# Causal attention by units of two heads and two query tiles, with masks copied into PSUM

## What was changed

The work is cut into 16 units: unit u is head pair u % 8 and token half u // 8, so the first eight units have query tiles 0 and 1 (128 and 256 keys), the last eight tiles 2 and 3 (384 and 512 keys). Keys and values of all pairs are kept. For a query tile the scores of the pair's two heads go to two banks, one product behind the other. The mask is no longer a product: VectorE (first tile of a unit) and ScalarE (second tile) copy zeros and the diagonal mask into the score bank over all keys beforehand, and the scores are accumulated onto it. All copies of transposed probabilities go to ScalarE, value copies to VectorE, and the weighing of a unit's first tile to GpSimd. `probs` and `pT` have one buffer each (`u % 1`). Each engine runs a fixed order per step n in which neighbouring units interleave. The layer norm ahead of the stage works in two halves.

```diff
-        diag_in, diag = mem.sb("diag_in", [P, P]), mem.sb("diag", [P, P], BF16)
...
+        qT, kT = mem.sb("qT", [P, 2, TWO]), mem.sb("kT", [P, PAIRS, T])
+        val = mem.sb("val", [P, PAIRS, TILES, P])
+        probs = [mem.sb(f"probs{i}", [P, 1, 2, (3 + i) * P]) for i in range(2)]
+        pT = mem.sb("pT", [P, 1, 2, 7, P])
+        top, bias = mem.sb("top", [P, 2, 2, 2]), mem.sb("bias", [P, 2, 2, 2])
...
+        ps = [mem.bank(f"b{k}") for k in range(8)]
+        QUERY, KEY, VALUE = ps[0], ps[1], ps[1]
+        SCORE = ((ps[4], ps[5]), (ps[6], ps[7]))
+        TURN = ((ps[0], ps[1]), (ps[2], ps[3]))
+        MIX, OUT = ps[3], ps[2]
...
+        exists = lambda u: 0 <= u < UNITS
+        pair_of, half_of = lambda u: u % PAIRS, lambda u: u // PAIRS
+        tile_of = lambda u, i: 2 * half_of(u) + i
+        tokens_of = lambda u: slice(half_of(u) * TWO, half_of(u) * TWO + TWO)
+        rows = lambda h: slice(DH * h, DH * h + DH)
+
+        turns_of = lambda u, i: u + 1 if i else u + 1 - PAIRS
...
-            sp.dma_start(diag_in[:], ins["c_diag"]).then_inc(const_in, 16)
+            sp.dma_start(mask[:, T - P:T], ins["c_diag"]).then_inc(mask_in, 16)
...
+            def query(u):
+                if not exists(u):
+                    return
+                pe.wait_ge(xn_ready, half_of(u) + 1)
+                if 1 <= u < 11:
+                    pe.wait_ge(q_out, u)
+                elif u >= 11:
+                    pe.wait_ge(pT_out[0][0], u - 10)
+                pe.matmul(QUERY[:, 0:TWO], w_q[:, pair_of(u), :], xn[:, tokens_of(u)], start=True, stop=True).then_inc(q_done, 1)
...
+            def key(u):
+                if not exists(u):
+                    return
+                pe.wait_ge(xn_ready, half_of(u) + 1)
+                if 1 <= u < 3:
+                    pe.wait_ge(k_out, u)
+                elif u >= 3:
+                    pe.wait_ge(v_out, u - 2)
+                pe.matmul(KEY[:, 0:TWO], w_k[:, pair_of(u), :], xn[:, tokens_of(u)], start=True, stop=True).then_inc(k_done, 1)
...
+            def value(u):
+                if not exists(u):
+                    return
+                pe.wait_ge(xn_ready, half_of(u) + 1)
+                if u < 9:
+                    pe.wait_ge(k_out, u + 3)
+                else:
+                    pe.wait_ge(pT_out[0][1], u - 8)
+                for i in range(2):
+                    t = tile_of(u, i)
+                    mm = pe.matmul(VALUE[:, i * P:(i + 1) * P], xn[:, t * P:(t + 1) * P], w_v[:, pair_of(u), :],
+                                    start=True, stop=True, skip_group_check=True)
                 mm.then_inc(v_done, 1)
...
+            def score(u, i):
+                if not exists(u):
+                    return
+                t = tile_of(u, i)
+                pe.wait_ge(q_out, u + 1)
+                pe.wait_ge(k_out, u + 1)
+                for h in range(2):
+                    pe.wait_ge(masked[i][h], u + 1)
+                keys = (t + 1) * P
+                for h in range(2):
+                    mm = pe.matmul(SCORE[i][h][:, 0:keys], qT[rows(h), u % 2, i * P:(i + 1) * P], kT[rows(h), pair_of(u), 0:keys],
+                                    start=False, stop=True, skip_group_check=True)
+                mm.then_inc(scored[i], 1)
+
+            def turn(u, i, h):
+
+                if not exists(u) or (i == 0 and half_of(u) == 0):
+                    return
+                tiles = (0, 1) if half_of(u) == 0 else (i,)
+                for k in tiles:
+                    pe.wait_ge(weighed[k][h], u + 1)
+                if i == 1:
+                    if h == 0:
+                        if u < 1:
+                            pe.wait_ge(xn_ready, 1)
+                        elif u < 3:
+                            pe.wait_ge(pT_out[1][0], u)
+                        else:
+                            pe.wait_ge(added, u - 2)
+                    elif h == 1:
+                        if u < 1:
+                            pe.wait_ge(xn_ready, 2)
+                        else:
+                            pe.wait_ge(oT_out, u)
+                else:
+                    if h == 0:
+                        if u < 14:
+                            pe.wait_ge(q_out, u + 3)
+                        else:
+                            pe.wait_ge(pT_out[0][0], u - 8)
+                    elif h == 1:
+                        if u < 13:
+                            pe.wait_ge(k_out, u + 4)
+                        else:
+                            pe.wait_ge(v_out, u + 1)
+                done = 0
+                for k in tiles:
+                    for j in range(tile_of(u, k) + 1):
+                        tp = pe.transpose(TURN[i][h][:, done * P:(done + 1) * P],
+                                           probs[k][:, u % 1, h, j * P:(j + 1) * P], shared.ident[:])
+                        done += 1
+                tp.then_inc(p_turned[i][h], 1)
...
+            def mix(u):
+                if not exists(u):
+                    return
+                keys = tile_of(u, 1)
+                pe.wait_ge(v_out, u + 1)
+                for h in range(2):
+                    pe.wait_ge(pT_out[1][h], turns_of(u, 1))
+                    if half_of(u):
+                        pe.wait_ge(pT_out[0][h], turns_of(u, 0))
+                for j in range(keys + 1):
                     for h in range(2):
-                        half = slice(DH * h, DH * h + DH)
-                        mm = pe.matmul(out_ps[half, j * P:T], val[:, p % 2, j, half], pT[:, h, j, j * P:T],
-                                       start=(j == 0), stop=(j == TILES - 1), skip_group_check=True)
+                        v = val[:, pair_of(u), j, rows(h)]
+                        if j < keys:
+                            mm = pe.matmul(MIX[rows(h), 0:TWO], v, pT[:, u % 1, h, j:j + keys + 1:keys, :],
+                                            start=(j == 0), stop=False, skip_group_check=True)
+                        else:
+                            mm = pe.matmul(MIX[rows(h), P:TWO], v, pT[:, u % 1, h, 2 * keys, :],
+                                            start=False, stop=True, skip_group_check=True)
...
+            def project_out(u):
+                if not exists(u):
+                    return
+                pe.wait_ge(oT_out, u + 1)
+                if u < 14:
+                    pe.wait_ge(pT_out[1][0], u + 3)
                 else:
-                    pe.wait_ge(added, p)
-                pe.matmul(in_ps[:], w_o[:, p, :], oT[:], start=True, stop=True).then_inc(projected, 1)
+                    pe.wait_ge(added, u)
+                pe.matmul(OUT[:, 0:TWO], w_o[:, pair_of(u), :], oT[:, u % 2, :], start=True, stop=True).then_inc(projected, 1)
...
+            for bank in SCORE[1] + SCORE[0]:
+                for k in range(TILES):
+                    mm = pe.matmul(bank[:, k * P:(k + 1) * P], shared.identb[:], shared.identb[:], start=(k == 0), stop=True,
+                                   skip_group_check=True)
+                mm.then_inc(opened, 1)
...
+            for n in range(-6, UNITS):
+                score(n + 3, 1)
+                turn(n + 2, 0, 1)
+                turn(n + 2, 1, 1)
+                query(n + 5)
+                project_out(n)
+                value(n + 3)
+                mix(n + 2)
+                score(n + 4, 0)
+                key(n + 6)
+                turn(n + 3, 1, 0)
+                turn(n + 3, 0, 0)
...
+            def query_out(u):
+                if not exists(u):
+                    return
+                act.wait_ge(q_done, u + 1)
+                if u >= 2:
+                    for i in range(2):
+                        act.wait_ge(scored[i], u - 1)
+                act.copy(qT[:, u % 2, :], QUERY[:, 0:TWO]).then_inc(q_out, 1)
+
...
+            def preset(u, i, h):
+
+                if not exists(u):
+                    return
+                t = tile_of(u, i)
+                if i == 0:
+                    if u >= 1:
+                        dve.wait_ge(exped[0][h], u)
+                elif i == 1:
+                    if u >= 1:
+                        act.wait_ge(exped[1][h], u)
+                keys = (t + 1) * P
+                act.copy(SCORE[i][h][:, 0:keys], mask[:, T - keys:T]).then_inc(masked[i][h], 1)
+
+            def exponentials(u, i, h):
+                if not exists(u):
+                    return
+                keys = (tile_of(u, i) + 1) * P
+                act.wait_ge(biased[i], u + 1)
+                if u >= 2:
+                    act.wait_ge(inverted[i], u - 1)
+                last = u - 1
+                if last >= 0:
+                    k = i if half_of(last) else 1
+                    act.wait_ge(p_turned[k][h], turns_of(last, k))
+                act.activation(probs[i][:, u % 1, h, 0:keys], SCORE[i][h][:, 0:keys], ACT.Exp, bias=bias[:, u % 2, i, h:h + 1],
+                               scale=scale, accum_out=total[:, u % 2, i, h:h + 1]).then_inc(exped[i][h], 1)
+
```

(263 more changed lines are left out.)

115 lines of the change are left out of this document (17 added, 98 removed).

## The program it belongs to

```python
x = x + _L1_attn_ref(_layernorm(x, axis=-1), P_q, P_k, P_v, P_o)

def _L1_attn_ref(x, P_q, P_k, P_v, P_o):          # 16 heads of 64; m = 512 tokens
    Q = jnp.einsum('bmd,hdk->bhmk', x, P_q)
    Kt = jnp.einsum('bmd,hdk->bhmk', x, P_k)
    Vt = jnp.einsum('bmd,hdv->bhmv', x, P_v)
    logits = jnp.einsum('bhmk,bhnk->bhmn', Q, Kt) * scale
    logits = jnp.where(causal[None, None], logits, -inf)
    weights = jax.nn.softmax(logits, axis=-1)
    o = jnp.einsum('bhmn,bhnv->bhmv', weights, Vt)
    return jnp.einsum('bhmv,hdv->bmd', o, P_o)
```

## Baseline

| what | value |
|---|---|
| median of 3 runs | 754.37 us (751.87 to 770.07) |
| the profiled execution | 750.56 us, its slowest core's span 748.7 us |
| spans of the cores | 734.9 to 748.7 us |
| causal stage, core 2 | first transpose at 119.17 us, last addition from 277.24 to 277.93 us |
| granted TensorE clock, 125 to 157 us | 0.50 |
| granted clock, 157 to 174 / 174 to 208 / 208 to 259 us | 0.79 / 1.00 / 0.90 to 0.91 |
| ScalarE copy of 128x512 from PSUM | 0.60 us (x16) |
| VectorE maximum over 128x512 | 0.69 us (x16) |
| GpSimd tensor by tensor, 128x512, in the layers | 1.05 to 1.28 us |

### Profiler output for the unedited kernel

The page is one execution under the profiler, slowest core; times in us unless marked ns, Lnnn a source line. Parts: engine busy times, 40 slices in busy tenths (PEclk is TensorE's granted clock), DMA queues, the critical chain, the costliest instruction groups (busy, mean ns, idle before and its releaser), DMA issues. The chain is left out here.

```text
span 748.7 us, 21567 instructions; the slowest of 8 cores (734.9 to 748.7 us)
## 1 busy us (share of the span) xinstructions
PE 639.4 (85%) x8400; PEld 394.0 (53%) x8400; DVE 535.9 (72%) x1134; ACT 389.3 (52%) x814; POOL 407.2 (54%) x305
## 2 busy tenths in 40 slices
PE   1744776999999966699999999999999999999966
PEld 0421232455555532357566666656665667576754
DVE  3799742245655546578889888988878898889842
ACT  1511652225444423466666666666666666667651
POOL 1134100000000006998988988998889888988821
PEclk9975687569998997799999999999999999999997
DMA  8910000000000002213152324424242424222310
GB/s 210 327 41 0 1 0 4 0 1 1 1 1 1 0 3 99 64 48 86 38 163 60 116 70 132 116 59 131 72 116 59 144 58 117 58 67 60 85 32 7
DMA packets 24292, 49.54 MB, mean 66 GB/s; under 512 B 4800, under 2 KB 8640, under 8 KB 23296
## 3 DMA queue, kind: packets, MB, share of 16 engines
q1 hardware_dynamic: 23232, 47.11, 21.8%
q10 hardware_dynamic: 960, 1.06, 0.5%
HBM read 22.85 MB, written 0.26 MB: 31 GB/s over the span
## 5 line engine op out<-in xcount | busy, mean ns | idle before, releaser
L1782 POOL TENSOR_TENSOR lay_rn<-lay_n2c,all_minus_half 128x16 f32<-128x16 f32 x48 | 139.8, 2913 | 25.2 <-DVE lay_n2c L1589 23.8
L1791 POOL TENSOR_TENSOR lay_qka<-lay_qkc,lay_qks 128x512 f32<-128x512 f32 x96 | 121.3, 1275 | 16.4 <-DVE lay_qks L1573 16.4
L1146 PE MATMUL lay_b<-all_w_qkv,all_x 128*128 128x512 f32 x192 | 99.7, 634 | 6.3 <-DVE all_x L1704 2.9
L1802 POOL TENSOR_TENSOR all_w_heads<-lay_qka,lay_rn 128x512 f32<-128x512 f32 x96 | 98.8, 1051 | 0.0
L115 POOL TENSOR_TENSOR lay_ln_rstd<-lay_ln_vareps,all_minus_half 128x4 f32<-128x4 f32 x1 | 1.0, 1007 | 158.1 <-DVE lay_ln_vareps L109 158.1
L1573 DVE TENSOR_TENSOR lay_qkc<-lay_b,lay_cos 128x512 f32<-128x512 f32 x96 | 65.6, 684 | 9.9 <-POOL lay_sin L1772 4.1
L1413 ACT ACTIVATE lay_sq<-lay_b 128x512 f32<-128x512 f32 x96 | 57.7, 603 | 28.9 <-DVE lay_qks L1573 25.7
L1197 PE MATMUL lay_b<-all_ident,all_w_heads 128*128 128x128 f32 x384 | 54.2, 281 | 18.6 <-POOL all_w_heads L1802 18.6
L1583 DVE TENSOR_REDUCE lay_n<-lay_sq 128x16 f32<-128x1024 f32 x48 | 58.0, 1209 | 10.7 <-ACT lay_sq L1413 10.0
L1197 PEld LDWEIGHTS lay_b<-all_ident,all_w_heads 128*128 128x128 f32 x384 | 46.2, 144 | 37.1 <-POOL all_w_heads L1802 26.4
L1573 DVE TENSOR_TENSOR lay_qks<-lay_b,lay_sin 128x512 f32<-128x512 f32 x96 | 65.3, 680 | 0.0
(11 more groups left out here) (206 smaller groups left out, 1298.3 us busy)
## 6 DMA issues: line engine op xcount, KB each, us to landing
lay_val<-lay_v_tok SPq DMA_DIRECT2D x144, 128.0 KB, 2.4
all_w_qkv<-w_qkv SPq DMA_DIRECT2D x6, 1536.0 KB, 8.0
lay_val<-lay_v_tok SPq DMA_DIRECT2D x94, 64.0 KB, 2.0
all_w_o<-w_o SPq DMA_DIRECT2D x6, 512.0 KB, 5.1
all_w_heads<-w_heads SPq DMA_DIRECT2D x1, 2048.0 KB, 13.8
all_w<-w SPq DMA_DIRECT2D x6, 341.0 KB, 4.9
all_w<-w SPq DMA_DIRECT2D x6, 192.0 KB, 5.5
rwkv_w_kvr<-w_kvr SPq DMA_DIRECT2D x1, 768.0 KB, 14.4
```

The source lines that it names most:

```text
L1146: pe.matmul(ps[PROJ[w][m % 2][j]][:], x0[:, at:at + P], w_qkv[:, l % 2, c0:c0 + BANK], start=True, stop=True).then_inc(proj[w][j], 1)
L1782: pool.tensor_tensor(rn[:, m % 2, w, :], n2c[:, m % 2, w, :], shared.minus_half[:, 0:HEADS], ALU.pow).then_inc(rnorm[w], 1)
L1791: pool.tensor_tensor(cut(qka[:, w, :], j), cut(qkc[:, w, :], j), cut(qks[:, w, :], j), ALU.add).then_inc(rotated[w][j], 1)
L1802: pool.tensor_tensor(heads(qkr[:, m % 2, w, :])[:, :, j * HALF:(j + 1) * HALF], cut(qka[:, w, :], j), rn[:, m % 2, w, :].unsqueeze(2).to_b ...
```

## Expected

TensorE was taken to bound the causal attention: 6.6 pairs saving 2.8 us each give 18.5 us, the rest of the slow part about 6, longer fill and drain cost 1; 24 us off gives 730 us, range 718 to 743.

## Measured

The kernel now needs 7.6% less time.

The changed kernel takes 696.07 us (median of 4 runs) against 753.12 us before: ratio 0.9244, 95% interval 0.9184 to 0.9304. The profiled execution took 694.83 us, its slowest core (3) a span of 693.1 us.

A forecast was written before the change was run, and what follows sets the result against it.

The forecast's parts named there:

- The overlap of the scores: Causal attention: the two heads' scores, in alternating row halves without mask product, cost about 2.6 us a pair, taking off 4.3 us.
- the mix: Existing attention products going to different halves of the array, 2560 columns in 2.37 us; the model for the new scores' overlap.
- The size of a pair: Causal attention at full clock: 12.6 us a pair of heads, some stalls included, TensorE needing about 11.4; before, 15.43 us.
- the first 35 us at the low clock: Opening part of the causal attention, where the forecast kept the low clock and let units gain about a third of a pair.
- the units gain about a third of a pair: Gain forecast for the attention's first 35 us, at the low clock, counted before the full-pair savings.
- 6.6 pairs: Head pairs in the causal attention forecast to save 2.8 us each, 18.5 us in all.
- The strongest rival that was named: Causal attention: waits leave TensorE gaps, clock stays at half, about 195 us against 159, ending at 790; any slowdown had 0.04.

## Afterwards

### Why the prediction was wrong, and what was right

**The main cause, with its number.** The causal stage shrank from 161.3 to 107.3 us on the slowest core, for three reasons. First, the two heads' score products now overlap in TensorE: with both put into the same half of the array the stage of the changed kernel took 15.4 us more, 2.12 us a pair of heads. Second, the mask products no longer stand between the score products: taken out of the old kernel, a pair went from 15.43 to 13.25 us, 17.4 us over eight pairs. Third, TensorE's clock stays at 1.00, or falls for 3 us, where in the old kernel it was at 0.50 for 31 to 51 us from near the start of the stage on.

The first two make 2.12 + 2.18 = 4.30 us a pair, of which 3.64 arrived (15.43 to 11.79 us); the other 0.66 the rest of the new order gives back, which was not taken apart. Eight pairs make 29.1 of the 54.0 us. The clock is some 21 more, an estimate: among the cores of the old kernel the stage takes 152.0 us with 30 us at 0.50 and 162.1 with 55, and the slowest had 52. With the old kernel's early idle times filled, the cores whose clock then was low for 7 us took 145.1 us. The remaining 4 us lie in the start and the end of the stage and weren't tested.

**What bounds the stage: right.** The prediction took TensorE as the bound before and after. After the change it is busy 17.00 of 17 us, and when the two heads' scores were kept from overlapping each pair became 2.1 us longer.

**The overlap of the scores: right.** It was expected from the mix, whose products sit in different column halves and pass 2560 columns in 2.37 us; both heads' scores against 512 keys took 1.13 us, as one head's had. The Trainium skill, TensorEngine Tiling (Array Packing), section Key Properties, says that tiles operate independently and can run their matmuls in parallel; the trace agrees for two tiles of 64 rows in float32, 1.13 us against 1.98 us in the same tile.

**The size of a pair: a little too long.** 12.6 us were forecast, 11.4 of them TensorE's work and the rest stalls by the single buffers and the long chain from score to transpose. It took 11.79, with TensorE busy 17.00 of 17 us: the work was 0.4 us more than forecast, and no stall showed in that stretch. The 0.8 us too many are 6.5 us over eight pairs. ScalarE and VectorE were forecast close under TensorE, and ScalarE was busy 15.46 of 17 us.

**The step that failed: the clock.** The sum left the changed kernel the first 35 us at the low clock, in which "the units gain about a third of a pair", gave the savings of a full pair to only 6.6 pairs, and put down nothing for the clock itself. The low clock was read as a property of this place in the program, and it isn't one. The changed kernel was at 1.00 there from 120 us on, on six of the eight cores, and back after 3 us on the other two. Without its opening products it fell to 0.50 on all eight and was back in 3 us. Even the old kernel, with its early idle times filled, was low for 10 us at most. At full clock from the start the forecast's own terms would have given eight pairs of 12.6 us and 13 us of start and end, 114 us for the 159 of the stage (first transpose to last addition), and a kernel of 754.4 - (159 - 114) = 709 us: the clock was the larger miss, the pair's length and the layers the smaller ones. The strongest rival that was named, 790 us with a clock that stays at half, had the right term with the wrong sign.

**What stays open.** What in the old order keeps the clock low is not settled. Idle time at its start has a large share: filled, the low stretch shrank from 31 to 51 us to at most 10, and on one core it didn't come. But in the old order TensorE was also busy 20.00 of 20 us at a clock of 0.50 (core 3, 146 to 166 us), so idle time alone isn't it; the missing overlap isn't it either, since the changed kernel without overlap kept the clock or had it back after 3 us. The 3.2 us that the layers are shorter weren't tested; with the mask products put back into the changed kernel's attention the same layers took 469 to 475 us by core, against 464 to 467, so they vary by more than that.

### What to carry to other kernels

When products use half of the array's rows, put two that use different halves next to each other, into different banks, and put small full-array products behind the group and not between: here that was worth some 29 of 161 us. Before a stretch at a low clock is carried over into a forecast, ask whether the change alters what TensorE does there: price the new order at both clocks and let the range hold both. Copies that take the place of products on the bounding engine may be worth little once the products are well placed: 1.4 us here, for 14.5 us of copies on ScalarE and 13.2 on VectorE.

### What the runs showed of the hardware

- A 128x128 bf16 product between two 64-row float32 products costs 0.27 us; two of them in a row behind two such products cost 0.12 us together.
- The clock can stay at 0.50 through 20 us in which TensorE is never idle (core 3 of the kernel before, 146 to 166 us, PE 20.00 of 20 us), and in another order of the same work it comes back 3 us after it fell. Its row:

```profile
146.00:166.00 20.00, 20.00 (x55) 10.93 (x54) 8.39 (x24) 5.45 (x18) 0.00 (x0) 0.50 0.00 1
```

- Filling idle time with products of the identity moved the fall of the clock (to 129 us on core 0 with 52 products, to 131 us on core 3 with all early idle times filled) and shortened it, from 31 to 51 us at 0.50 to 17 to 34 and to 3 to 10 us. It prevented the fall on one of six cores.
- Two 64x512 float32 score products in different halves of the array's rows, written to different banks, took 1.13 us together; in the same half they took 1.98 us.
